# Leading each block row with four loads that need no row sums, and keeping 68 blocks instead of 66

### Which function is being tuned?

```python
def reference(x, adj, W, b, gamma, beta):
    h = maximum(layernorm(x), 0)
    A = adj + I
    d = rsqrt(A.sum(axis=1))
    out = (d[:, None] * A * d[None, :]) @ (h @ W + b)
    out = (out - out.mean(0)) * rsqrt(out.var(0) + 1e-5) * gamma + beta
    return x + leaky_relu(out, 0.01)
```

### What does the change do?

HELD goes from 21 to 22, which lets block (3, 8) and block (10, 15) stay: BAND of rows 3 and 10 grows by one each. A row leads with up to four far pieces instead of two; rows 8 to 12, where there are fewer, may lead with second reads whose y is known (column at most r - 2), which then leave the list after row 15. By the lists these are three blocks in row 10 (column 8), four in row 11 (column 9) and four in row 12 (column 10). The reduction of the far sums moves from the row's close to the fold before it. From row 7 on the far sums are added by a matmul with the identity, and ScalarE instead of VectorE hands on the degree. Three constants of the plan change.

```diff
--- before.py
+++ after.py
@@ -11,8 +11,10 @@
 RB = TS // P
 HALF = TS // 2
 SLOTS = 25
-HELD = 21
+HELD = 22
 LATE_ROW = 13
+LEAD = 4
+ACT_DEGREE = 7
 BANKS = 7
 RESTART_BANK = {0: 0, 1: 6}
 LN_BANKS = (5, 6)
@@ -46,6 +48,17 @@
 AGAIN_ROWS = [g for g in range(2, G) if g + BAND[g] < G - 1] + [0, 1]
 
 
+def early_again():
+
+
+    early, left = {}, [(g, c) for g in AGAIN_ROWS for c in range(g + BAND[g] + 1, G)]
+    for r in range(8, LATE_ROW):
+        known = [gc for gc in left if gc[1] <= r - 2]
+        early[r] = known[:max(0, LEAD - len(far_pieces(r)))]
+        left = [gc for gc in left if gc not in early[r]]
+    return early
+
+
 def far_pieces(g):
 
 
@@ -64,7 +77,7 @@
 
 
     lower, far = list(range(g)), far_pieces(g)
-    lead, far = far[:2], far[2:]
+    lead, far = far[:LEAD], far[LEAD:]
     n = len(lower) + len(far)
     at = {-(-(i + 1) * n // g) - 1: c for i, c in enumerate(lower)}
     order = lead + [at[t] if t in at else far.pop(0) for t in range(n)]
@@ -87,8 +100,12 @@
         return steps[-1]
 
     adds = fars = 0
+    early = early_again()
     for g in range(G):
         order = row_order(g)
+        first_step = len(steps)
+        for gc in early.get(g, ()):
+            new_step("again", *gc, -1)["fars"] = fars
         blocks = sum(not isinstance(c, tuple) for c in order)
         nth = 0
         for t, c in enumerate(order):
@@ -106,10 +123,11 @@
                     step["load"]["split"] = g
                 step["folds"] = nth == blocks - 1
                 step["closes_row"] = nth == blocks
-            if t == 0 and g >= 1:
-                step["deg"] = g - 1
             step["fars"] = fars
-    again = [(g, c) for g in AGAIN_ROWS for c in range(g + BAND[g] + 1, G)]
+        if g >= 1:
+            steps[first_step]["deg"] = g - 1
+    read = [gc for gcs in early.values() for gc in gcs]
+    again = [(g, c) for g in AGAIN_ROWS for c in range(g + BAND[g] + 1, G) if (g, c) not in read]
     again[XT_AT:XT_AT] = [None, None]
     half = 0
     for t, gc in enumerate(again):
@@ -124,7 +142,7 @@
 
 
 LOAD, TURN, FIRST, ADD, CLOSE, FOLD, PIECE = 2.49, 2.6, 1.25, 2.5, 1.5, 0.75, 2.1
-PRODUCT, COLD, PART, DEGREE, SCALE = 1.97, 3.6, 2.9, 1.5, 2.8
+PRODUCT, COLD, PART, DEGREE, SCALE = 1.97, 3.6, 3.6, 1.9, 3.2
 
 
 def make_plan(steps):
@@ -202,9 +220,9 @@
 
     for step in steps:
         ld = step["load"]
-        if (step["g"], step["t"]) == (LATE_ROW, 0) and step["kind"] != "again":
+        if (step["g"], step["t"]) == (LATE_ROW, 0) and not reserved:
             reserve()
-        if step["kind"] in ("again", "xt") and len(reserved) == 1:
+        if step["deg"] == G - 1:
             reserve()
             reserve()
         while min(free_at.values()) > now["load"] - 2 * LOAD and pe_step(min(free_at.values())):
@@ -228,7 +246,7 @@
             now["act"] = max(now["act"], ld["land"]) + PIECE * size
             free_at[s] = now["act"]
         elif step["kind"] == "tile":
-            if step["block"] == 1 and step["g"] >= 1 and far_pieces(step["g"] - 1):
+            if step["block"] == 1 and 1 <= step["g"] <= ACT_DEGREE:
                 while step["g"] - 1 not in y_at:
                     assert pe_step(float("inf"))
             took = CLOSE if step["closes_row"] else FIRST if step["block"] == 1 else ADD
@@ -244,7 +262,7 @@
                 waiting.append(dict(kind="deg", g=g, seq=-1, ready=lambda g=g, at=at: at if g in parts_done else None))
         elif step["kind"] == "again":
             ld["sum_end"] = ld["land"]
-            enqueue_product(ld, True)
+            enqueue_product(ld, step["t"] >= 0)
     while waiting:
         assert pe_step(float("inf"))
     assert len(products) == G * G
@@ -525,10 +543,14 @@
                 wait_load(pe, ld)
                 if g >= 1:
                     pe.wait_ge(deg_ready, g)
+                with_far = g >= ACT_DEGREE and far_pieces(g)
+                if with_far:
+                    pe.wait_ge(far_summed, g + 1)
+                    nc.tensor.matmul(dps[:, 0:RB], ident, farsum[:, g % 2], start=True, stop=False)
                 for k in range(RB // 2):
                     for r in range(RB):
                         nc.tensor.matmul(dps[:, r:r + 1], tile(ld)[:, k, P * r:P * (r + 1)], ones[:, 0:1],
-                                         start=k == 0 and r == 0, stop=False)
+                                         start=k == 0 and r == 0 and not with_far, stop=False)
 
             def degree(g):
                 pe.wait_ge(summed, closing_load[g]["summed"])
@@ -628,7 +650,7 @@
                                                     accum_out=farpart[:, g % 2, k + r, at:at + 1])
                     last.then_inc(far_done, 1)
                 g = step["deg"]
-                if g is not None and not far_pieces(g):
+                if g is not None and g >= ACT_DEGREE:
                     act.wait_ge(deg_mm, g + 1)
                     nc.scalar.activation(deg[:, g % 2], dps[:, 0:RB], ACT.Identity, bias=ones[:, 0:1]).then_inc(deg_ready, 1)
                 if (step["g"], step["t"]) == EVAC_AT:
@@ -675,17 +697,18 @@
                         if g >= 1:
                             dve.wait_ge(deg_mm, g)
                         link(nc.vector.tensor_tensor(rs[:], racc[:, 0], racc[:, 1], ALU.add))
+                        if pieces := far_pieces(g):
+                            dve.wait_ge(far_done, step["fars"])
+                            nc.vector.tensor_reduce(farsum[:, g % 2].unsqueeze(2),
+                                                    farpart[:, g % 2, :, 0:pieces[-1][4] + 1],
+                                                    AX.X, ALU.add).then_inc(far_summed, 1)
                     if step["closes_row"]:
                         wait_rest(dve, ld)
                         for k in range(2, RB):
                             dve.wait_ge(summed, sums)
                             nc.vector.tensor_tensor(rs[:], rs[:], tile(ld)[:, k], ALU.add).then_inc(summed, 1)
                             sums += 1
-                        if pieces := far_pieces(g):
-                            dve.wait_ge(far_done, step["fars"])
-                            nc.vector.tensor_reduce(farsum[:, g % 2].unsqueeze(2),
-                                                    farpart[:, g % 2, :, 0:pieces[-1][4] + 1],
-                                                    AX.X, ALU.add).then_inc(far_summed, 1)
+                        if g < ACT_DEGREE:
                             dve.wait_ge(deg_mm, g + 1)
                             dve.wait_ge(far_summed, g + 1)
                             nc.vector.scalar_tensor_tensor(deg[:, g % 2], dps[:, 0:RB], 1.0, farsum[:, g % 2],
```

### What does the profiler show before the change?

One profiled execution on the slowest core, in us unless ns is written; L12 is line 12 of the kernel. 1 busy time (PEld: TensorE's weight loads), 2 busy tenths in 40 slices (PEclk: granted clock), 3 DMA queues, 4 the chain that ended last, 5 costly groups with the idle time before them and its releaser, 6 DMA issues.

```text
span 815.9 us, 11697 instructions
## 1 busy us (share of the span) xinstructions
PE 604.1 (74%) x4836; PEld 467.6 (57%) x4836; DVE 527.1 (65%) x552; ACT 135.5 (17%) x181; POOL 65.6 (8%) x62
## 2 busy tenths in 40 slices
PE   0344556465656769797778896979898989999893
PEld 0233344253545657585657585858676666788661
DVE  1783874446465869898979889899999950100213
ACT  3704934342322020101010000000000000000102
POOL 0122010000000000100000101010100011111300
PEclk9999566868695959797969696989897989999997
DMA  9999999999999999999999999999999999999994
GB/s 370 422 419 420 421 420 420 422 418 420 403 423 414 420 412 415 412 417 415 419 391 422 371 415 367 414 415 408 420 420 421 418 419 421 420 419 422 420 419 164
DMA packets 50564, 332.31 MB, mean 407 GB/s; under 512 B 5456, under 2 KB 5712, under 8 KB 14416
## 3 DMA queue, kind: packets, MB, share of 16 engines
q1 hardware_dynamic: 50224, 331.37, 98.7%
q10 hardware_dynamic: 288, 0.20, 0.1%
HBM read 329.45 MB, written 2.10 MB: 406 GB/s over the span
## 4 chain that ended last, share of the span: by engine, by line
issue 32%; PE 25%; DVE 24%; DMA 14%; POOL 3%; ACT 1%; DVEq 0%; ACTq 0%; POOLq 0%; SPq 0%
PE acc L518 23%; DVE racc L670 19%; DMA tiles<-adjt_dram 13%; POOL tiles L467 2%; DMA tiles<-consts_dram 1%; PE dps L536 1%; POOL dinv L471 1%; DVE rs L682 1%; PE dps L545 1%; POOL y L475 1%; DVE tiles L710 1%; DVE tiles L701 1%; DVE tiles L703 0%; DVE rs L677 0%; PE acc L563 0%
## 5 line engine op out<-in xcount | busy, mean ns | idle before, releaser
L518 PE MATMUL acc<-tiles,y 128*64 128x256 f32 x4096 | 491.7, 400 | 40.9 <-POOL y L475 20.6
L670 DVE TENSOR_TENSOR racc<-racc,tiles 128x1024 f32<-128x1024 f32 x340 | 418.0, 1229 | 58.2 <-DMA tiles<-adjt_dram 37.5
L518 PEld LDWEIGHTS acc<-tiles,y 128*64 128x64 f32 x4096 | 356.3, 145 | 156.8 <-issue 49.5
L627 ACT ACTIVATE tiles<-tiles 128x2048 f32<-128x2048 f32 (+3 forms) x68 | 105.5, 1553 | 246.2 <-DMA tiles<-adj_dram 246.2
L530 PE MATMUL dps<-cst,tiles 128*128 128x1 f32 x256 | 49.9, 325 | 74.7 <-DMA tiles<-adjt_dram 74.7
L530 PEld LDWEIGHTS dps<-cst,tiles 128*128 128x128 f32 x256 | 48.8, 293 | 81.4 <-DMA tiles<-adjt_dram 81.4
L730 DVE TENSOR_TENSOR tiles<-acc,rs 128x256 f32<-128x256 f32 x16 | 6.7, 417 | 111.7 <-PE acc L518 111.7
L471 POOL TENSOR_TENSOR dinv<-deg,power 128x4 f32<-128x4 f32 x16 | 20.7, 1296 | 546.7 <-DVE deg L691 352.0
L536 PE MATMUL dps<-cst,rs 128*128 128x1 f32 x128 | 29.8, 354 | 26.5 <-DVE rs L682 26.5
L665 DVE TENSOR_TENSOR racc<-tiles 128x1024 f32<-128x1024 f32 x16 | 19.6, 1227 | 40.2 <-DMA tiles<-adjt_dram 39.6
L536 PEld LDWEIGHTS dps<-cst,rs 128*128 128x128 f32 x128 | 28.5, 328 | 27.7 <-DVE rs L682 27.7
(11 more groups left out here) (41 smaller groups left out, 150.2 us busy)
## 6 DMA issues: line engine op xcount, KB each, us to landing
tiles<-adjt_dram SPq DMA_DIRECT2D x239, 1024.0 KB, 15.5
tiles<-adj_dram SPq DMA_DIRECT2D x45, 1024.0 KB, 17.7
tiles<-adjt_dram SPq DMA_DIRECT2D x34, 512.0 KB, 16.0
tiles<-adj_dram SPq DMA_DIRECT2D x12, 768.0 KB, 15.1
tiles<-xn_dram SPq DMA_DIRECT2D x1, 2048.0 KB, 8.1
tiles<-xt_dram SPq DMA_DIRECT2D x2, 1024.0 KB, 17.6
out_dram<-tiles SPq DMA_DIRECT2D x4, 256.0 KB, 2.6
out_dram<-tiles SPq DMA_DIRECT2D x2, 512.0 KB, 2.7
```

What stands on the lines that cost most here:

```text
L518: mm = nc.tensor.matmul(row[F * h:F * (h + 1), :], y[:, RB * u["c"] + k, :], tile(ld)[:, k, HALF * h:HALF * (h + 1)], start=opens and k == ...
L627: last = nc.scalar.activation(piece(ld)[:, r], piece(ld)[:, r], ACT.Copy, accum_out=farpart[:, g % 2, k + r, at:at + 1])
L670: nc.vector.tensor_tensor(racc[:], racc[:], tile(ld)[:, 2 * a:2 * a + 2], ALU.add).then_inc(summed, 1)
```

### How fast was the old version?

| what | value |
|---|---|
| median of 3 runs (lowest to highest) | 818.37 us (815.56 to 821.98) |
| the profiled execution, its span | 817.73 us, 815.9 us |
| PE, PEld busy | 604.1 us (74%), 467.6 us (57%) |
| DVE, ACT, POOL busy | 527.1, 135.5, 65.6 us (65%, 17%, 8%) |
| HBM read, written | 329.45 MB, 2.10 MB; 406 GB/s over the span |
| granted TensorE clock, mean | 0.861 |

### What happened to the run time?

Run time went up by 3.8%.

The changed kernel takes 850.61 us (median of 4 runs, 848.14 to 851.95) against 818.61 us in the same comparison: 1.0383 times the time before, with a 95% interval of 1.0354 to 1.0411. It is 32 us slower.

The account below looks back on a forecast made before the run. The DMA queue was taken to bound the kernel: 818.4 - 5.0 (fewer reads) - 4 (moved second reads) + 1 (new stalls and tail) = about 810.5 us, range 803 to 820.

Parts of the forecast that it names:

- Two blocks fewer to read, -5.0 us: Far reads of the whole kernel: kept blocks go from 66 to 68, far data from 54 to 52 MB, saving 5.0 us.
- A slot's turn of 7 to 8 us, which three slots just cover, with 1 to 2 us of new stalls: Ends of rows 4 to 7, 10 and 11: product, release and transfer take 7 to 8 us; 1 to 2 us lost.
- The sum itself: Whole kernel: 818.4 - 5.0 - 4 + 1 = about 810.5 us.
- Moved second reads need no sum, so about 4 of 6 us come back: Starts of rows 10 to 12: eleven second reads fill dry stretches costing 6.0 us, regaining about 4.
- The tail adds 0 to 2 us: After row 15: about 43 loads take some 107 us, TensorE catches up only at the end; 0 to 2 us added.
- The rival: Three slots do not cover a turn: seven row ends lose 1.5 us more each, tail 4 us late; about 823 us.
- The count of products, 58: Tail after row 15: TensorE owes about 58 products, near 100 us at 1.7 each.

### Why was the prediction wrong?

The forecast was about 810.5 us, 8 us faster than before; the change made the kernel 32 us slower, 850.6 us. The main cause is that one slot fewer circulates at the ends of many rows: at six of them 22 of 25 slots now hold blocks that wait for a row's degree, which leaves three for new loads, and three do not bridge the time in which no slot comes free. Raising the held count from 21 to 22 alone, in the kernel before, cost 12.5 us; taking it back in the changed kernel gave 13.2 us. A kernel with the old count and one slot less in all cost 20.9 us with the same reads. Two smaller causes add to it: with no second reads moved the changed kernel took 10.1 us less, and with the old way of the far sums to the degree in rows 7 to 9 it took 7.0 us less. With all three undone it took 27.0 us less.

- **Two blocks fewer to read, -5.0 us: right in the bytes.** HBM reads fell from 329.45 to 327.35 MB. No run shows the 5.0 us by themselves: in the kernel with the higher count alone this saving stood against some 17.5 us of new stalls.
- **A slot's turn of 7 to 8 us, which three slots just cover, with 1 to 2 us of new stalls: the step that failed.** It was priced with a product at TensorE's full rate (1.6 us) in a steady flow. At a row's end there is no flow. With the higher count alone, in row 10, the first block of the next row landed at 467.0 us and the next load into its slot at 477.5 us: a turn of 10.5 us. Half of the closing block had landed at 463.3 us, and the first slot came free at 472.7 us, behind TensorE's sum of that half (3.57 us), VectorE's last sums, the degree's matmuls (1.87 us) and a product that took 3.63 us. When that half landed, the queue had its other half and three loads left, some 8.7 us at 2.5 us a block; the next load was issued 9.5 us and landed 14.2 us after it. In the kernel before there were four loads and the other half, some 11.2 us, against a landing after 14.3 us. The queue's dry stretch grew from 1.7 to 4.3 us. By the landings in the two traces, 16.5 us of new stalls lie behind the closings of rows 5 to 7 and 9 to 12, 1.8 to 3.0 us each; behind rows 3, 4 and 8, which hold one block more too, there is little. Row 9 holds no block more; row 10 has lost its far piece, a load whose slot needs no product, but whether that is the reason was not tried apart.
- **The sum itself was low.** It added 1 us for new stalls of 1 to 2 us and a tail of 0 to 2 us, whose middles make 2.5 us.
- **The clock in that stretch.** TensorE's granted clock fell to 0.50, the 1.2 GHz level, while TensorE waited 7.67 us for the closing block (0.81 from 458 to 460 us, 0.50 from 460 us on). It stood there through that block's half sum, the degree's matmuls and nearly all of the first product, and was back at 1.00, the 2.4 GHz level, from 474 us on. So the first product took 3.63 us where one in the tail takes 1.73 us. The Trainium skill, page "TensorE: Matmul & The Clock Gate", section "Part 1: The HAM clock gate", says that "the default state is throttled, and activity releases the throttle"; in this stretch the trace agrees, with 0.50 after the wait and 1.00 after the work.
- **Moved second reads need no sum, so about 4 of 6 us come back: wrong.** They need no sum but still a product, and TensorE's program has that product behind the degree. At the turn of row 10 of the changed kernel the first of them landed before the degree's matmuls began, and still the next load was issued only at 491.1 us, 9.8 us after the half sum had begun (start us, us, what):

```profile
481.29 3.58 PE L552 MATMUL dps<-cst,tiles 128*128 128x1 f32 x16 [10.90 <-DMA tiles<-adjt_dram]
...
485.62 1.86 PE L558 MATMUL dps<-cst,rs 128*128 128x1 f32 x8 [0.76 <-DVE rs L709]
...
491.13 7.91 SPq L471 DMA_DIRECT2D tiles<-adjt_dram  x5
```

In the changed kernel loading ended at about 821.7 us with the moved reads and at 818.8 us without. A load that ScalarE alone frees needs no product, but rows 10 to 12 of this kernel have no such load.
- **The tail adds 0 to 2 us: mis-sized, and the moved reads are why.** TensorE had little slack in the tail before: the prediction has it catch up 35 us before the queue stops, but in the whole tail its products waited 1.6 us for loads (its gaps near 763 us are waits for VectorE and ScalarE). The products behind row 15, before and after (busy us, mean ns, idle before and its cause):

```profile
L518 PE MATMUL acc<-tiles,y 128*64 128x256 f32 x1084 | 124.7, 385 | 1.6 <-DMA tiles<-adjt_dram 1.6
L536 PE MATMUL acc<-tiles,y 128*64 128x256 f32 x908 | 104.2, 383 | 0.0
```

In the changed kernel loading ended at about 821.7 us, 99 us after the last degree was worked in at 722.6 us, while TensorE worked almost without a pause to 835.5 us, 112.9 us after it. The count of products, 58, was near (908 matmul records are 57 products), but "near 100 us" left out the matmuls that spread and exchange the closing rows' scales and statistics, 13.8 us of busy time (10.0 and 3.8), part of it overlapped. With the second reads put back behind row 15 the kernel took 840.5 us, 10.1 us less; of the 10.7 us between the two profiled spans, 7.8 us were the shorter end behind the last load.
- **The degree's new path was not priced.** In rows 7 to 9 the half sum on TensorE now waits for VectorE's far sum, although its own block has landed. In row 7 its 3.55 us then ended after VectorE's last sums instead of before them, and the degree's matmuls began 2.6 us after those sums instead of at once. With VectorE adding the far sums again in these rows the kernel took 843.6 us, 7.0 us less.
- **The rival named the mechanism but not its size.** The prediction's other side was three slots that do not cover a turn, at 1.5 us for each of seven row ends, and a TensorE that ends 4 us late, 823 us in all. Its own terms make more, 818.4 - 5.0 + 10.5 + 4 = about 828 us, and it had listed six such row ends, not seven. The direction of both terms held; the tail was 9.1 us later instead of 4, and the degree's path was missing.

With the held count, the moved reads and the degree's path all undone 823.6 us remain, 4.6 us above the time before. What costs these, the leads of four far pieces, the earlier reduction or the plan's constants, was not tried apart.

### What carries over to other kernels?

Before you give a buffer slot to data that saves a read, measure from the landing of the block that the held ones wait for to the next landing in a freed slot, and compare it with the loads that are left for that time: here 14.2 us against half a block and three blocks at 2.5 us each. A load that needs less work hides a wait only if what frees its slot does not itself stand behind that wait. An addition put first in a group of matmuls makes those behind it wait for its producer, as the half sum did here. And work moved out of a tail that loading bounds can make it a tail that compute bounds.

### What did the runs show of the hardware that was not expected?

The lower clock falls on the products that the queue waits for: at the turn of row 10, with the higher held count alone, the 16 matmuls of the first product took 3.63 us at a granted clock of 0.50, against 1.73 us in the tail at 1.00. Stretches at or near 0.50 come back at the ends of most rows, where TensorE waits for the closing block, and the mean granted clock is 0.861 before and 0.846 after.
